# V weights loaded uncast and cast on VectorE, with V4 to V7 spread between the halves of Q, K and G

### What is the reference?

```python
xn = _layernorm(x)
# attention with a decayed state, H=8 heads of 64
q = _phi(xn @ W_Q.T); k = _phi(xn @ W_K.T); v = xn @ W_V.T      # phi(u) = elu(u) + 1
S = g4 * S + k v^T ;  z = g3 * z + k ;  out_t = (S q) / (z q + EPS)   # scan over t
attn = (out * sigmoid(xn @ W_g_w.T + W_g_b)) @ W_O.T
# router: softmax of 8 logits, top 2, low-rank experts (R=4)
base = xn @ W_lin.T + b_lin
out_k = einsum(einsum(xn, left[idx]), right[idx])
x = x + attn + base + sum_k(weights * out_k)
```

### What does the change do?

The V weights now come as float32 in four quarters on SyncE's queue, right behind x0 to x3 and ahead of the small constants. They land in the memory that `wlin_sb` takes later, and VectorE casts each quarter, between its copies of the transposed chunks 1 to 3. GpSimd's queue starts with the first half of Q once the first quarter of V is there, and loads `wlin` when all four casts are done. TensorE multiplies zero tiles (`warm`) after its first two transposes. The transposes and V matmuls of chunks 4 to 7 each lie between halves of Q, K and G; the router's `tgp(0)` comes after V of chunk 7. The accumulators are `ring4[m]` in all projections, and V of chunks 4 to 7 uses other banks. The masks' exponential moves behind Q.

```diff
+    wv32 = wlin_sb[:, :].bitcast(F32)
...
+    vb = ring4 + [SYb[0], SYb[1], SYb[0], T1f]
...
 # SyncE
+        def load_wv(i):
+            o = 2 * FH * i
+            SY.dma_start(wv32[:, o : o + 2 * FH],
+                         wv_d[:, o : o + 2 * FH]).then_inc(d_wv[i], 16)
...
         load_x(2)
         load_x(3)
+        for i in range(4):
+            load_wv(i)
         SY.dma_start(small[:, :], small_d[:, :]).then_inc(d_sm, 16)
...
 # GpSimd
-        GP.wait_ge(d_x[0], 16)
-        for i in range(4):
-            o = 2 * FH * i
-            GP.dma_start(wv_sb[:, o : o + 2 * FH], wv_d[:, o : o + 2 * FH]).then_inc(d_wv[i], 16)
+        GP.wait_ge(d_wv[0], 16)
         wload_half(wq_sb, wq_d, 0, d_wq)
         xload(4)
+        wload_half(wq_sb, wq_d, 1, d_wq)
+        wload_half(wk_sb, wk_d, 0, d_wk)
         xload(5)
-        wload_half(wq_sb, wq_d, 1, d_wq)
+        wload_half(wk_sb, wk_d, 1, d_wk)
         xload(6)
         xload(7)
-        wload_half(wk_sb, wk_d, 0, d_wk)
-        wload_half(wk_sb, wk_d, 1, d_wk)
+        wload_half(wg_sb, wg_d, 0, d_wg)
         wload(lg_sb, lg_d, d_lg)
-        wload_half(wg_sb, wg_d, 0, d_wg)
         wload_half(wg_sb, wg_d, 1, d_wg)
...
         xload(9)
+        GP.wait_ge(dv_cast, 4)
+        wload(wlin_sb, wlin_d, d_wl)
+        wload(wo_sb, wo_d, d_wo)
...
-        wload(wlin_sb, wlin_d, d_wl)
-        wload(wo_sb, wo_d, d_wo)
 # TensorE
+    def warm(n):
+        for _ in range(n):
+            TE.matmul(SYb[0][:, :], S_blk[:, 0:128], S_blk[:, 0:512], start=True, stop=True)
...
         xtr(0)
+        TE.wait_ge(dv_ini, 3)
+        warm(4)
         xtr(1)
+        warm(6)
         TE.wait_ge(dv_xev, 1)
         xtr(2)
-        TE.wait_ge(dv_xev, 2)
-        TE.wait_ge(d_wv[0], 16)
-        for c in range(4):
-            if c == 3:
-                xtr(3)
-            TE.wait_ge(dv_xev, c + 1)
-            vproj(c, ring4[c], 0, 2)
-        for i in range(1, 4):
-            TE.wait_ge(d_wv[i], 16)
-            for c in range(4):
-                vproj(c, ring4[c], 2 * i, 2 * i + 2)
+        for i in range(2):
+            TE.wait_ge(dv_cast, i + 1)
+            for c in range(2):
+                TE.wait_ge(dv_xev, c + 1)
+                vproj(c, vb[c], 2 * i, 2 * i + 2)
+        TE.wait_ge(dv_xev, 3)
+        vproj(2, vb[2], 0, 4)
+        xtr(3)
+        for i in range(2, 4):
+            TE.wait_ge(dv_cast, i + 1)
+            for c in range(3):
+                vproj(c, vb[c], 2 * i, 2 * i + 2)
+        TE.wait_ge(dv_xev, 4)
+        vproj(3, vb[3])
...
         TE.wait_ge(d_wq[1], 16)
         for m in range(4):
+            if m == 2:
+                xtr(4)
             fproj(wq_sb, 0, m, ring4[m], pe_q, 4, 8)
-        TE.wait_ge(dv_xev, 4)
-        xtr(5)
-        for c in (4, 5):
-            TE.wait_ge(dv_xev, c + 1)
-            TE.wait_ge(dv_q, c - 3)
-            vproj(c, ring4[c - 4])
+        TE.wait_ge(dv_xev, 5)
+        vproj(4, vb[4])
...
         TE.wait_ge(d_wg[1], 16)
         for m in range(4):
-            fproj(wg_sb, 0, m, ring4[(m + 2) % 4], pe_g, 4, 8)
-        TE.wait_ge(dv_xev, 7)
+            if m == 2:
+                xtr(7)
+            fproj(wg_sb, 0, m, ring4[m], pe_g, 4, 8)
+        TE.wait_ge(dv_xev, 8)
+        vproj(7, vb[7])
         TE.wait_ge(d_lg, 16)
         tgp(0)
-        for c in (6, 7):
-            TE.wait_ge(dv_xev, c + 1)
-            TE.wait_ge(ac_g, c - 5)
-            vproj(c, L[c - 6])
...
 # VectorE
+    def cast_wv(i):
+        o = 2 * FH * i
+        VE.wait_ge(d_wv[i], 16)
+        VE.tensor_copy(wv_sb[:, o : o + 2 * FH], wv32[:, o : o + 2 * FH]).then_inc(dv_cast, 1)
...
         stats(3)
+        cast_wv(0)
         xev_v(1)
+        cast_wv(1)
         xev_v(2)
+        cast_wv(2)
         xev_v(3)
+        cast_wv(3)
         VE.wait_ge(d_sm, 16)
...
 # ScalarE
+        for c in range(4):
+            vev(c, vb[c])
         SE.wait_ge(dv_dec, 2)
...
-        SE.wait_ge(dv_mk, 1)
-        SE.activation(masks[:, :], mtmp, AF.Exp).then_inc(ac_mk, 1)
-        for c in range(4):
-            vev(c, ring4[c])
         xn(4)
-        xn(5)
         for m in range(4):
             SE.wait_ge(pe_q, m + 1)
             eexp(m, ring4[m])
+        SE.wait_ge(dv_mk, 1)
+        SE.activation(masks[:, :], mtmp, AF.Exp).then_inc(ac_mk, 1)
...
```

More of the change, by code:

```diff
@@ L147, in build_core @@
     pe_av, pe_st, pe_ytr, pe_o = sem("pe_av"), sem("pe_st"), sem("pe_ytr"), sem("pe_o")
+    dv_cast = sem("dv_cast")
     dv_ini, dv_st, dv_bn, dv_xev = sem("dv_ini"), sem("dv_st"), sem("dv_bn"), sem("dv_xev")
@@ L519, in pe_program @@
             fproj(wq_sb, 0, m, ring4[m], pe_q, 0, 4)
-        TE.wait_ge(dv_xev, 3)
-        xtr(4)
         TE.wait_ge(d_wq[1], 16)
         for m in range(4):
+            if m == 2:
+                xtr(4)
             fproj(wq_sb, 0, m, ring4[m], pe_q, 4, 8)
-        TE.wait_ge(dv_xev, 4)
-        xtr(5)
-        for c in (4, 5):
-            TE.wait_ge(dv_xev, c + 1)
-            TE.wait_ge(dv_q, c - 3)
-            vproj(c, ring4[c - 4])
+        TE.wait_ge(dv_xev, 5)
+        vproj(4, vb[4])
         TE.wait_ge(d_wk[0], 16)
         for m in range(4):
[L533 to L537, removed]
+            TE.wait_ge(dv_q, m + 1)
+            fproj(wk_sb, 0, m, ring4[m], pe_k, 0, 4)
         TE.wait_ge(d_wk[1], 16)
         for m in range(4):
-            fproj(wk_sb, 0, m, ring4[(m + 2) % 4], pe_k, 4, 8)
-        xtr(6)
+            if m == 2:
+                xtr(5)
+            fproj(wk_sb, 0, m, ring4[m], pe_k, 4, 8)
         TE.wait_ge(dv_xev, 6)
-        xtr(7)
+        vproj(5, vb[5])
         TE.wait_ge(d_wg[0], 16)
         for m in range(4):
+            if m == 3:
+                xtr(6)
             TE.wait_ge(dv_k, m + 1)
-            fproj(wg_sb, 0, m, ring4[(m + 2) % 4], pe_g, 0, 4)
+            fproj(wg_sb, 0, m, ring4[m], pe_g, 0, 4)
+        TE.wait_ge(dv_xev, 7)
+        TE.wait_ge(ac_v, 5)
+        vproj(6, vb[6])
         TE.wait_ge(d_wg[1], 16)
         for m in range(4):
-            fproj(wg_sb, 0, m, ring4[(m + 2) % 4], pe_g, 4, 8)
-        TE.wait_ge(dv_xev, 7)
+            if m == 2:
+                xtr(7)
+            fproj(wg_sb, 0, m, ring4[m], pe_g, 4, 8)
+        TE.wait_ge(dv_xev, 8)
+        vproj(7, vb[7])
         TE.wait_ge(d_lg, 16)
         tgp(0)
-        for c in (6, 7):
-            TE.wait_ge(dv_xev, c + 1)
-            TE.wait_ge(ac_g, c - 5)
-            vproj(c, L[c - 6])
         for c in range(NCH):
@@ L563, in pe_program @@
             if c == 0:
+                TE.wait_ge(ac_g, 3)
                 TE.wait_ge(ac_v, 7)
@@ L614, in pe_program @@
                 if c == 0:
-                    TE.wait_ge(dv_xev, 8)
+                    TE.wait_ge(ac_v, 8)
                 elif c != 3:
@@ L788, in dve_program @@
         stats(4)
+        phi(0, ring4[0], fm(qfm, 0)[:, 0:512], dv_q)
+        xev_v(4)
+        for m in range(1, 4):
+            phi(m, ring4[m], fm(qfm, 0)[:, 512 * m : 512 * m + 512], dv_q)
         stats(5)
-        xev_v(4)
-        for m in range(2):
-            phi(m, ring4[m], fm(qfm, 0)[:, 512 * m : 512 * m + 512], dv_q)
+        VE.wait_ge(ac_dec, 3)
+        qt(0)
+        stats(6)
+        phi(4, ring4[0], fm(kfm, 0)[:, 0:512], dv_k)
         xev_v(5)
-        for m in range(2, 4):
-            phi(m, ring4[m], fm(qfm, 0)[:, 512 * m : 512 * m + 512], dv_q)
-        stats(6)
+        for m in range(1, 4):
+            phi(4 + m, ring4[m], fm(kfm, 0)[:, 512 * m : 512 * m + 512], dv_k)
         stats(7)
[L798 to L801, removed]
         xev_v(6)
@@ L819, in dve_program @@
                 ktm(c)
+            if c == 0:
+                VE.wait_ge(ac_mk, 1)
             VE.wait_ge(pe_sc, c + 1)
@@ L983, in act_program @@
             eexp(m, ring4[m])
[L984 to L987, removed]
+        SE.wait_ge(dv_mk, 1)
+        SE.activation(masks[:, :], mtmp, AF.Exp).then_inc(ac_mk, 1)
+        vev(4, vb[4])
+        xn(5)
         for m in range(4):
             SE.wait_ge(pe_k, m + 1)
-            eexp(4 + m, ring4[(m + 2) % 4])
+            eexp(4 + m, ring4[m])
+        xn(6)
+        vev(5, vb[5])
+        xn(7)
+        vev(6, vb[6])
         for m in range(4):
-            tanhg(0, m, ring4[(m + 2) % 4])
+            tanhg(0, m, ring4[m])
+        vev(7, vb[7])
         xn(8)
         e8exp(0)
-        vev(6, L[0])
-        vev(7, L[1])
         xn(9)
```

### Where does the old version spend its time?

The page is one execution under the profiler, slowest core; times in us unless marked ns, Lnnn a source line. Parts: engine busy times, 40 slices in busy tenths (PEclk is TensorE's granted clock), DMA queues, the critical chain, the costliest instruction groups (busy, mean ns, idle before and its releaser), DMA issues.

```text
span 255.9 us, 5310 instructions; the slowest of 8 cores (254.5 to 255.9 us)
## 1 busy us (share of the span) xinstructions
PE 236.8 (93%) x1701; PEld 118.2 (46%) x1701; DVE 161.7 (63%) x426; ACT 75.6 (30%) x128; POOL 61.9 (24%) x99
## 2 busy tenths in 40 slices
PE   0168999999989999999999999999999999999996
PEld 0134444454545555444444554454545555545443
DVE  3755575848947688666556657547566776787522
ACT  2653857386154422324232021111111111000000
POOL 0791100011235421405050403012213030444000
PEclk9999999999999999999999999999999999999999
DMA  6999999999999055343434222223222323135433
GB/s 151 230 141 271 239 174 166 260 182 186 188 221 327 6 145 166 67 161 61 164 43 137 71 84 85 102 83 104 85 102 85 104 85 115 69 136 195 166 125 121
DMA packets 20510, 35.86 MB, mean 140 GB/s; under 512 B 12226, under 2 KB 12802, under 8 KB 20228
## 3 DMA queue, kind: packets, MB, share of 16 engines
q1 hardware_dynamic: 17588, 24.89, 32.0%
q0 software_dynamic: 2896, 10.64, 22.2%
HBM read 32.00 MB, written 8.39 MB: 158 GB/s over the span
## 4 chain that ended last, share of the span: by engine, by line
PE 86%; DMA 6%; DVE 3%; issue 2%; ACT 2%; DVEq 0%; ACTq 0%; POOLq 0%
PE PJ L369 27%; PE L L391 18%; PE L L435 9%; PE PJ L362 9%; DMA wv_sb<-wv 4%; PE L L369 3%; PE PJ L391 3%; PE SY L383 2%; DMA x_sb<-x 2%; PE SY L407 2%; PE T L421 1%; PE T L340 1%; PE SY L411 1%; PE T L429 1%; PE PJ L435 1%
## 5 line engine op out<-in xcount | busy, mean ns | idle before, releaser
L391 PE MATMUL L<-wlin_sb,xnfm 128*128 128x512 bf16 x208 | 49.2, 379 | 0.0
L327 POOL TENSOR_SCALAR S_blk<-S_sb,small_s 128x260 bf16<-128x260 f32 x30 | 28.8, 974 | 81.4 <-DVE S_sb L857 81.2
L391 PEld LDWEIGHTS L<-wlin_sb,xnfm 128*128 128x128 bf16 x208 | 20.0, 98 | 24.4 <-issue 1.0
L680 DVE TENSOR_SCALAR e_sb<-e_sb 128x512 bf16<-128x512 bf16 x32 | 9.7, 302 | 30.7 <-ACT e_sb L935 30.7
L935 ACT ACTIVATE e_sb<-PJ 128x512 bf16<-128x512 f32 x28 | 16.5, 593 | 40.6 <-PE PJ L369 39.4
L369 PE MATMUL PJ<-xnfm,wk_sb 128*128 128x512 bf16 x112 | 26.6, 380 | 1.2 <-ACT th_g L942 1.2
L911 ACT ACTIVATE xn_tm<-x_sb,nmr,rstd 128x1024 bf16<-128x1024 f32 x16 | 19.9, 1241 | 25.4 <-POOL nmr L283 23.9
L435 PE MATMUL L<-wo_sb,ygfm 128*128 128x512 bf16 x104 | 26.7, 379 | 0.0
L369 PE MATMUL PJ<-xnfm,wg_sb 128*128 128x512 bf16 x112 | 26.6, 379 | 0.0
L369 PE MATMUL PJ<-xnfm,wq_sb 128*128 128x512 bf16 x112 | 26.6, 380 | 0.0
L362 PE MATMUL PJ<-wv_sb,xnfm 128*128 128x512 bf16 x96 | 23.7, 389 | 0.6 <-DMA wv_sb<-wv 0.6
(11 more groups left out here) (136 smaller groups left out, 335.7 us busy)
## 6 DMA issues: line engine op xcount, KB each, us to landing
ro_sb<-x SPq DMA_DIRECT2D x16, 512.0 KB, 3.4
out<-ro_sb SPq DMA_DIRECT2D x15, 512.0 KB, 2.8
x_sb<-x SPq DMA_DIRECT2D x10, 512.0 KB, 8.8
x_sb<-x POOLq DMA_DIRECT2D x6, 512.0 KB, 21.2
wlin_sb<-wlin POOLq DMA_DIRECT2D x1, 2048.0 KB, 39.8
wv_sb<-wv POOLq DMA_DIRECT2D x4, 256.0 KB, 11.4
wq_sb<-wq POOLq DMA_DIRECT2D x2, 512.0 KB, 17.6
wk_sb<-wk POOLq DMA_DIRECT2D x2, 512.0 KB, 24.5
```

Of the source, the lines that this page charges most:

```text
L327: GP.tensor_scalar(S_blk[:, :].rearrange("p (q w) -> p q w", q=4)[:, :, 65 * e : 65 * e + 65], S_sb[:, :].rearrange("p (q w) -> p q w", q= ...
L391: TE.matmul(lb(c, n)[:, :], xnk(k, c), wlin_sb[:, D * k + 512 * n : D * k + 512 * n + 512], start=False, stop=False)
L680: VE.tensor_scalar(e_sb[:, 512 * i : 512 * i + 512], e_sb[:, 512 * i : 512 * i + 512], 1.0, None, ALU.min).then_inc(dv_m, 1)
```

### How long did it take before?

| | before |
|---|---|
| time, median of 3 runs | 258.63 us (258.45 to 258.86) |
| the profiled execution: its time, its span | 256.98 us, 255.9 us |
| PE busy | 236.8 us, 93% of the span |
| DVE busy | 161.7 us, 63% |
| ACT busy | 75.6 us, 30% |
| POOL busy | 61.9 us, 24% |
| PE in the first 16 us | three transposes of 8, otherwise idle |
| chain that ended last, by engine | PE 86%, DMA 6%, DVE 3%, issue 2%, ACT 2% |

### Faster or slower?

The edit cost 0.9% of the run time.

The changed kernel takes 260.49 us, median of 7 runs (260.07 to 262.96); the kernel before takes 258.63 us in the same rounds. The ratio is 1.009, with an interval from 1.0063 to 1.0117: slower by 1.6 to 3.0 us, or 0.6 to 1.2%.

What follows compares the result with a forecast made beforehand. TensorE is nearly always busy after the first 63 us, so changes there reach the end: 3.5 us router loss less 0.4 us V gain less 0.7 us packing is 2.4 us later, 261.0 us, range 257.8 to 262.8.

Steps and rivals of the forecast that it cites:

- The router's term: Router's logits now follow V6 and V7, which puts 3.5 us more of TensorE's work before VectorE's waiting copy.
- The gain on V: V of chunks 0 to 3: last quarter, cast and fourteen matmuls end near 26.6 us, only 0.4 us gained.
- The 0.7 us allowed for better packing: Some 0.7 us taken off the 3.1 us of delay for better packing, leaving 2.4 us.
- The way to the other side: Quarters arrive 1.6 us apart, V ends near 22.7 us, 4.3 us gain outweighs router's 3.5 us: 257.8 us; faster 0.22.
- the prediction's own bound of some 3 us: V of chunks 0 to 3: 10.2 us for 32 matmuls, about 7.2 us warm, unbroken; at most some 3 us.
- The sum: 3.5 - 0.4 = 3.1 us later, less some 0.7 us for packing: 2.4 us, so 261.0 us; slower 0.66.

### Why was the prediction right?

**The main cause.** The change is slower because the router's logits now come behind V of chunks 6 and 7. The sequence of 9.5 us, nearly all on VectorE, from the logits to the first product with the masked scores of chunk 0 starts later by that work, and TensorE, which had V6 and V7 to fill the time, waits 3.9 us instead of 0.45 us for the first product with those scores. Moving the logits ahead of V7 in the changed kernel, nothing else, brought it from 260.49 to 257.88 us (ratios to the kernel before of 1.009 and 0.9975), with a wait of 2.2 us. Moving them behind V6 and V7 in the old kernel, with ScalarE's exponential for them put behind its copies of V and nothing else changed, brought it from 258.45 to 261.93 us, with a wait of 3.9 us.

**The router's term, 3.5 us for the logits that come two V chunks later: right.** Two V chunks of 1.73 us each lie between the old and the new place, and in the old kernel with this part alone the logits came 3.42 us later, counted from Q. That kernel lost 3.5 us by the medians, 2.3 to 3.2 us by the interval of the ratio; the lower clock behind the wait is in this.

**The gain on V, forecast 0.4 us: too small, and for a wrong reason.** The prediction let the transfers hold TensorE back: x at one chunk in 2.5 us, so the last V quarter there at 22.5 to 23.4 us, then a cast of 1 us, and V done near 26.6 us. The last quarter landed at 20.27 us in the slowest core, and at 18.8 us at the earliest. A cast took 0.69 us, and the last one stood behind the copy of chunk 3 and not behind its transfer. V began as before (16.16 against 16.27 us on average), and Q started 1.64 us earlier (24.52 against 26.16 us): the gain lies in the products of V themselves, which ran faster at first and with fewer breaks.

What of this reaches the logits is not fixed. In the two profiled executions that are compared they are late by 2.74 us on average, so of the 3.45 us less 1.64 us that would leave 1.8 us, another 0.9 us was lost between Q and the logits: most cores waited 0.2 to 1.0 us for the second half of the Q weights, and two waited 1.6 and 1.9 us for ScalarE's scaled chunk 4. The net gain is 0.7 us there. But in three more kernels with the new order of loads (logits ahead of V7, zero tiles in the wait, constants ahead of V) no core waited for chunk 4, and only 0.2 us were lost in that place; with the logits ahead of V7 and with the zero tiles, the net gain is 1.6 and 1.3 us, against the one traced execution of the kernel before. The timed runs do not fix it better: the ratios of the changed kernel (1.0063 to 1.0117) and of the old one with the router late (1.0089 to 1.0123) overlap.

The cast moves 1024 float32 columns in the time that the statistics need for 512. The Trainium skill, "VectorE: DVE Perf Modes", section "The perf-mode tier table (the rule you actually need)", says that a copy between SBUF tiles runs at twice the base rate in float32; this trace agrees, with 0.69 us for the cast of 1024 columns and 0.69 us for the statistics of 512.

**The 0.7 us allowed for better packing: the size was a guess, and what stands in its place is the clock.** The prediction took it that nothing changes behind the first 63 us. But the granted clock falls: 0.50 from 68 to 70 us in the slowest core, right behind the wait in which TensorE was idle for 3.93 us. Over the cores the stretch from the first product with the masked scores to the end grew by 0.79 us on average, by up to 1.5 us. The slower products cost more than that, for they make TensorE reach the K product of the loop's second step (the next K) later and so hide the 1.2 us that it waited there for ScalarE on every core of the old kernel. With the logits moved ahead of V7 in the changed kernel both cases stand side by side: the two cores whose clock fell have no such wait, the six others have it. With 16 products of zero tiles put into the wait of the changed kernel the clock stayed at 1.00, the stretch went back to 192.63 us against 192.65 us, the 1.2 us wait came back, and the time fell by 0.7 us, to 259.77 us.

The Trainium skill, "TensorE: Matmul & The Clock Gate", section "Part 1: The HAM clock gate (the "warmup" mystery)", says that the clock has a level of 1.2 GHz after idling and one of 2.4 GHz when the engine is busy; the trace agrees, with 0.50 behind the wait and 1.00 from 75 us.

**The way to the other side, V quarters 1.6 us apart, V done near 22.7 us and 257.8 us: the quarters came nearly so, the rest did not.** They landed 1.5 to 2.3 us apart (the mean spacing of each core), and V still ended at 25.6 us in the slowest core. The 4.3 us of gain that this way gave to V go against the prediction's own bound of some 3 us: 32 products that start at 16.81 us and need 7.2 us, as the prediction worked out, are not done before 24.0 us.

**The sum.** 2.4 us were forecast, and 1.9 us by the medians or 2.3 us by the ratio were measured. The direction and the largest term rest on the right mechanism. That the number came so near is in part luck: the gain on V was put too low, the lower clock was left out, and the 0.7 us between them had nothing behind it.

What was not tried: the uncast V loads alone in the old kernel, the first zero tiles alone, and the logits as early as before. In the changed kernel the first V products ran at full rate (four in 1.08 us, where they took 1.86 us); that the zero tiles ahead of them did that is likely, and not shown.

### What carries over to other kernels?

Before work is moved to pack one engine better, look for the longest chain on another engine that starts from it: here a product of under 1 us of TensorE starts a sequence of 9.5 us, nearly all on VectorE, so it belongs as early as its inputs allow, with independent matmuls behind it. The longer wait for the scores brought a lower clock behind it, and the slower products then hid the 1.2 us wait for the next K, so the effect of such a move is read from the time of a fixed later instruction, not from a sum of waits.

### What did the runs show of the hardware?

A wait of 3.9 us of an idle TensorE was followed by a lower granted clock on all eight cores, in every run of the changed kernel, of the old one with the router late and of the one with the constants first (mean over the span 0.980 to 0.993). A wait of 2.2 us was followed by it on some cores only: on two of eight in the profiled execution, and on 27 of 56 over the seven runs. Products of zero tiles kept the clock up: with 3.62 us of them in the wait, leaving about 0.5 us idle, it was 0.999 or 1.000 on every core of the profiled execution. A lower clock can hide another wait: in the profiled executions of the six kernels, the 1.2 us wait for the next K stands on each core with a clock of 0.999 or 1.000, and on none with a lower one.
